# Scan stage of a two-layer network: GpSimd's passes given to ScalarE and VectorE, the softplus given to GpSimd, and a new order of every engine's items

**Trace summary.** How to read it: one execution, slowest core, us unless ns; L and a number is a source line. 1 busy time by engine, 2 the same in 40 slices (tenths; PEclk the granted TensorE clock), 3 DMA queues, 4 the chain that set the end, 5 groups by cost and what they waited for, 6 DMA issues and landing times. The chain is left out here.

```text
span 5310.3 us, 106195 instructions
## 1 busy us (share of the span) xinstructions
PE 4839.3 (91%) x34549; PEld 2570.3 (48%) x34549; DVE 4303.8 (81%) x6792; ACT 3169.3 (60%) x5747; POOL 1456.1 (27%) x1065
## 2 busy tenths in 40 slices
PE   6769999999999999999999599996999999857998
PEld 4623333333333333333333477774656665555666
DVE  5769999999999999999999588876988898882000
ACT  2428888888888888888888122322445444432111
POOL 1101111111111111111111333333666665643233
PEclk8969999999999999999999799997889989857999
DMA  5931222211222212222212211111000000044442
GB/s 163 331 57 35 50 53 42 52 41 38 52 53 42 50 39 41 52 53 42 48 40 39 78 36 48 36 48 51 19 20 26 19 19 20 23 172 145 137 157 98
DMA packets 236412, 339.97 MB, mean 64 GB/s; under 512 B 60119, under 2 KB 169938, under 8 KB 227132
## 3 DMA queue, kind: packets, MB, share of 16 engines
q1 hardware_dynamic: 219744, 275.39, 21.4%
q0 software_dynamic: 16192, 58.43, 3.1%
HBM read 205.62 MB, written 136.18 MB: 64 GB/s over the span
## 5 line engine op out<-in xcount | busy, mean ns | idle before, releaser
L693 DVE TENSOR_REDUCE at_mxp<-at_ps_m 128x2 f32<-128x1024 f32 x2092 | 2525.7, 1222 | 80.9 <-PE at_ps_m L746 60.7
L666 ACT ACTIVATE at_prob<-at_ps_s 128x512 f32<-128x512 f32 x4100 | 2228.3, 596 | 317.6 <-PE at_ps_s L736 270.5
L756 PE MATMUL at_ps_o<-at_prob,at_vs 128*32 128x256 f32 x16384 | 1311.8, 392 | 14.0 <-ACT at_osum L672 14.0
L736 PE MATMUL at_ps_s<-at_qs,at_ks 51*128 51x512 f32 x4100 | 1035.3, 499 | 2.6 <-ACT at_prob L666 2.6
L746 PE MATMUL at_ps_m<-at_ks,at_qs 49*128 49x512 f32 x4184 | 856.9, 405 | 68.5 <-DMA at_ks<-t_parts 53.1
L736 PEld LDWEIGHTS at_ps_s<-at_qs,at_ks 51*128 51x128 f32 x4100 | 384.3, 183 | 852.0 <-ACT at_prob L666 851.5
L756 PEld LDWEIGHTS at_ps_o<-at_prob,at_vs 128*32 128x32 f32 x16384 | 322.9, 108 | 775.2 <-ACT at_prob L666 388.2
L563 POOL TENSOR_TENSOR at_total<-at_total,at_minus 128x16 f32<-128x16 f32 x65 | 189.6, 2917 | 1126.1 <-DMA at_total<-at_osum 1126.1
L746 PEld LDWEIGHTS at_ps_m<-at_ks,at_qs 49*128 49x128 f32 x4184 | 403.3, 189 | 92.4 <-DMA at_ks<-t_parts 53.5
L2305 ACT ACTIVATE ex_hid<-ex_ps_h,ex_b 128x512 f32<-128x512 f32 x128 | 88.0, 687 | 389.0 <-PE ex_ps_h L2321 389.0
L1496 DVE SCALAR_TENSOR_TENSOR sc_cv<-sc_xc,sc_conv_w,sc_cv 128x512 f32<-128x512 f32 x255 | 265.3, 1072 | 20.6 <-issue 6.6
(11 more groups left out here) (304 smaller groups left out, 6199.6 us busy)
## 6 DMA issues: line engine op xcount, KB each, us to landing
t_parts<-pr_parts SPq DMA_DIRECT2D x64, 512.0 KB, 6.4
ex_w<-in_fw SPq DMA_DIRECT2D x32, 1024.0 KB, 7.5
at_qs<-t_parts SPq DMA_DIRECT2D x102, 256.0 KB
at_ks<-t_parts SPq DMA_DIRECT2D x102, 256.0 KB
t_buf<-at_blank POOLq DMA_DIRECT2D x64, 384.5 KB, 3.2
at_vs<-t_v SPq DMA_DIRECT2D x17, 1024.0 KB, 4.8
ex_rest<-t_buf SPq DMA_DIRECT2D x16, 1026.0 KB, 5.1
t_v<-pr_vaug SPq DMA_DIRECT2D x64, 256.0 KB, 5.6
```

The costliest lines, as they stand in the source:

```text
L666: nc.scalar.activation(prob[0 if up is None else (t + 1) % 2][:, j, :], ps_s[bank][:, :], ACT.Exp).then_inc(s_read, 1)
L693: nc.vector.tensor_reduce(out[:, s4, k + i, 2 * pair:2 * pair + 2], ps_m[i][:, :, :], AX.X, ALU.max).then_inc(mx_read, 1)
L736: nc.tensor.matmul(ps_s[bank][:, :], ks[s][a:a + QROWS, j // 2, t1 * P:(t1 + 1) * P], qs[s][a:a + QROWS, j // 2, c * T:(c + 1) * T], start ...
L756: last = nc.tensor.matmul(ps_o[32 * j:32 * j + 32, q0:q1], vs[s][:, t, 32 * j:32 * j + 32], prob[t % 2][:, j, q0:q1], start=(t == 0 and ha ...
```

**Timings so far.**

- median of 3 runs: 5316.94 us (5313.96 to 5324.16)
- the profiled execution: 5311.8 us, span 5310.3 us
- TensorE busy, whole span: 4839.3 us (91%)
- VectorE busy: 4303.8 us (81%)
- ScalarE busy: 3169.3 us (60%)
- GpSimd busy: 1456.1 us (27%)
- granted TensorE clock, mean: 0.93

**Computes.**

```python
xc = x.reshape(b, c, CHUNK, h, p); Bc, Cc = ...; dtc = softplus(...)
dA = dtc * A
cum = jnp.cumsum(dA, axis=2)
seg = cum[:, :, :, None, :] - cum[:, :, None, :, :]
decay = jnp.where(tri[None, None, :, :, None], jnp.exp(seg), 0.0)
scores = jnp.einsum('bcin,bcjn->bcij', Cc, Bc)
att = scores[..., None] * decay * dtc[:, :, None, :, :]
y_intra = jnp.einsum('bcijh,bcjhp->bcihp', att, xc)
decay_to_end = jnp.exp(cum[:, :, -1:, :] - cum)
states = jnp.einsum('bcln,bclh,bclhp->bchpn', Bc, dtc * decay_to_end, xc)
new = carry * dec[:, :, None, None] + st          # over the chunks
y_inter = jnp.einsum('bcln,bclh,bchpn->bclhp', Cc, jnp.exp(cum), prev_states)
# then y = y_intra + y_inter + D * x, times silu(z), RMS norm, output projection, residual
```

**Change tried.** GpSimd no longer makes the segment masks (ScalarE does, one head at a time with the step as the scale), nor the inputs weighted for the state and the skip term. ScalarE makes the input times the step, and the input times D, one head at a time straight from PSUM, in place of a copy; VectorE weights the keys (btw) instead of the inputs for the state product, which is one product for each head instead of one for all. The carried outputs take in the skip term, again for each head. The running sums of all four sub-blocks are made at once (cum). The softplus is computed by GpSimd. The first norm is two fused passes on VectorE, the output weights are multiplied by the batch's gate vector once in a batch (wob), the residual is added by VectorE in the next turn, and each of the norms has its own buffers. The rotation of the banks and the order of the items of all four engines within a turn are new. The diff is cut to its core.

```diff
-A_TURN = (["cum1", "seg1", "xT1", "ct4", "ct0", "ct1"]
-          + ["gT0", "cum2", "seg2", "xT2", "out0", "ct2", "ct3", "dt"]
-          + ["gT1", "cum3", "seg3", "xT3", "out1", "z0", "z1"]
-          + ["gT2", "cum0", "seg0", "xT0", "out2", "z2", "z3", "gT3", "uT0", "uT1", "out3"])
-A_FIRST = ["uT0", "uT1", "ct4", "ct0", "ct1", "ct2", "ct3", "dt", "z0", "z1", "z2", "z3", "vT0", "vT1", "cum0", "seg0", "xT0"]
+A_TURN = (["xT1", "dt", "seg1", "ct4", "ct0", "seg2", "ct1", "xT2", "ct2", "z0", "gT0", "xT3", "ct3", "z1", "seg3", "out0"]
+          + ["gT1", "cum", "seg0", "z2", "out1", "z3", "gT2", "uT0", "uT1", "gT3", "out2", "out3", "xT0"])
...
-                def weigh_inputs(i, s):
-                    pool.wait_ge(xdt_done, i * SUB + s + 1)
-                    nc.gpsimd.tensor_tensor(xde[s % 2][:, :, :], xdt[s % 2][:, :, :], over_h(ex[s % 2][:, 1, :]), ALU.mult).then_inc(xde_done, 1)
-                    nc.gpsimd.tensor_tensor(xd[s % 2][:, :, :], xtok[s % 2][:, :, :], over_h(dvec[:, :]), ALU.mult)
...
+                def softplus_argument(n):
+                    pool.wait_ge(ez_done, n + 1)
+                    nc.gpsimd.tensor_tensor(zp[:, :, :], ez[:, :, :], twos[:, :, :], ALU.add)
                     pool.drain()
+                    nc.gpsimd.tensor_tensor(zq[:, :, :], zp[:, :, :], mone[:, :, :], ALU.pow)
                     pool.drain()
+                    nc.gpsimd.tensor_tensor(zq[:, :, :], zq[:, :, :], ez[:, :, :], ALU.mult)
                     pool.drain()
+                    nc.gpsimd.tensor_tensor(zw[:, :, :], zq[:, :, :], zq[:, :, :], ALU.mult)
+                def softplus_series(n, h):
                     pool.drain()
+                    nc.gpsimd.tensor_scalar(zp[:, :, :], zw[:, :, :], 1.0 / 17, None, ALU.mult)
+                    for k in range(15, 1, -2):
+                        pool.drain()
+                        nc.gpsimd.tensor_scalar(zp[:, :, :], zp[:, :, :], 1.0 / k, None, ALU.add)
+                        pool.drain()
+                        nc.gpsimd.tensor_tensor(zp[:, :, :], zp[:, :, :], zw[:, :, :], ALU.mult)
+                    pool.drain()
+                    nc.gpsimd.tensor_scalar(zp[:, :, :], zp[:, :, :], 1.0, 2.0, ALU.add, ALU.mult)
+                    pool.drain()
+                    nc.gpsimd.tensor_tensor(zp[:, :, :], zp[:, :, :], zq[:, :, :], ALU.mult)
+                    pool.drain()
+                    nc.gpsimd.tensor_tensor(dts[h][:, :, :], zp[:, :, :], vpos[:, :, :], ALU.add)
+                    pool.drain()
+                    nc.gpsimd.tensor_tensor(dA[h][:, :, :], dts[h][:, :, :], a_neg[:, :].unsqueeze(1).to_broadcast([P, SUB, NH]), ALU.mult).then_inc(dA_done, 1)
...
+                def gate(i, h, s, old):
                     pool.wait_ge(y_read, i * SUB + s + 1)
-                    nc.gpsimd.tensor_tensor(xd[s % 2][:, :, :], xd[s % 2][:, :, :], ysum[s % 2][:, :, :], ALU.add)
-                    pool.drain()
-                    nc.gpsimd.tensor_tensor(g[s % 2][:, :], xd[s % 2][:, :, :].rearrange("p h c -> p (h c)"), sz[h][:, s, :], ALU.mult).then_inc(g_done, 1)
+                    nc.gpsimd.tensor_tensor(g[s % 2][:, :], ysum[s % 2][:, :, :].rearrange("p h c -> p (h c)"), sz[h][:, s, :], ALU.mult).then_inc(g_done, 1)
...
+                def centre(h):
+                    for s in range(SUB):
+                        nc.vector.scalar_tensor_tensor(xh[:, s, :], xin[h][:, s, :], mv1[:, s, 0:1], g_front[:, 0, :], ALU.subtract, ALU.mult)
+                def spread(n):
+                    dve.drain()
+                    dve.wait_ge(r1_done, n + 1)
+                    for s in range(SUB):
+                        nc.vector.scalar_tensor_tensor(xh[:, s, :], xh[:, s, :], rstd1[:, s:s + 1], g_front[:, 1, :], ALU.mult, ALU.add)
...
+                def key_weights(turn, i, h, s):
                     r = s % 2
                     dve.wait_ge(sc_done, i * SUB + s + 1)
                     nc.vector.tensor_tensor(sm[r][:, :], ps_sc[:, 0:P], upper[:, :], ALU.mult)
-                    nc.vector.tensor_copy(btok[r][:, :], ps_sc[:, P:P + NS]).then_inc(sc_read, 1)
-                    dve.wait_ge(a_out, place(turn, f"xT{s}")[0] + 1)
-                    nc.vector.tensor_tensor(xdt[r][:, :, :], xtok[r][:, :, :], over_h(dts[h][:, s, :]), ALU.mult).then_inc(xdt_done, 1)
-                    dve.drain()
+                    if s == 0:
+                        dve.wait_ge(a_out, place(turn, "cum")[0] + 1)
+                    nc.vector.tensor_tensor(btw[r][:, :, :], ps_sc[:, P:P + NS].unsqueeze(1).to_broadcast([P, NH, NS]),
+                                            ex[h][:, 1, s, :].unsqueeze(2).to_broadcast([P, NH, NS]), ALU.mult).then_inc(sc_read, 1)
+                def attention_weights(turn, i, s):
+                    r = s % 2
+                    dve.drain()
+                    dve.wait_ge(a_out, place(turn, f"seg{s}")[0] + 1)
                     nc.vector.tensor_tensor(att[r][:, :, :], decay[r][:, :, :], sm[r][:, :].unsqueeze(1).to_broadcast([P, NH, P]), ALU.mult).then_inc(att_done, 1)
...
+                def carried_outputs(i, h, s, skip, old):
                     r = s % 2
-                    heads = lambda t: t[:, :].rearrange("p (h c) -> p h c", h=NH)
+                    dve.wait_ge(a_out, skip + 1)
+                    if old:
+                        dve.wait_ge(g_done, i * SUB + s - 1)
                     dve.wait_ge(in_done, i * SUB + s + 1)
-                    nc.vector.tensor_tensor(ysum[r][:, :, :], heads(ps_in), over_h(ex[r][:, 0, :]), ALU.mult).then_inc(in_read, 1)
+                    for k in range(NH):
+                        last = nc.vector.scalar_tensor_tensor(ysum[r][:, k, :], ps_in[:, k * HP:(k + 1) * HP], ex[h][:, 0, s, k:k + 1], xd[r][:, k, :], ALU.mult, ALU.add)
+                    last.then_inc(in_read, 1)
...
+                        carried_outputs(i, h, 0, skip0, old)
+                        key_weights(turn, i, h, 1)
+                        spread(i + 2)
+                        step_sizes(turn, i + 1)
+                        next_state(i, h, 0, False)
+                        conv_tail(1 - h, c == CPB - 1)
+                        attention_weights(turn, i, 1)
+                        own_outputs(i, 0)
+                        second_variance()
+                        carried_outputs(i, h, 1, place(turn, "xT1")[0], old)
+                        key_weights(turn, i, h, 2)
+                        next_state(i, h, 1, False)
+                        convolve(turn, 1 - h, 0)
+                        own_outputs(i, 1)
...
+                def segment_mask(n, h, s, used):
+                    act.wait_ge(dA_done, n + 1)
+                    if used is not None:
+                        act.wait_ge(a_done, used + 1)
+                    for k in range(NH):
+                        last = nc.scalar.activation(segm[s % 2][:, k, :], lower[:, :], ACT.Copy, scale=dA[h][:, s, k:k + 1])
+                    last.then_inc(seg_set, 1)
...
+                def skip_inputs(turn, n, h, s, old):
+                    bank = take(turn, f"xT{s}")
+                    if old:
+                        act.wait_ge(in_read, n * SUB + s - 1)
+                    for k in range(NH):
+                        nc.scalar.activation(xdt[s % 2][:, k, :], bank[:, k * HP:(k + 1) * HP], ACT.Copy, scale=dts[h][:, s, k:k + 1])
+                    for k in range(NH):
+                        last = nc.scalar.activation(xd[s % 2][:, k, :], bank[:, k * HP:(k + 1) * HP], ACT.Copy, scale=dvec[:, k:k + 1])
+                    last.then_inc(a_out, 1)
...
+                        skip_inputs(turn, i, h, 1, old)
+                        steps(turn)
+                        segment_mask(i, h, 3, place(turn, "seg1")[0])
+                        decays(turn, i, 1, old)
+                        conv_inputs(turn, 1 - h, 4)
+                        conv_inputs(turn, 1 - h, 0)
+                        decays(turn, i, 2, True)
                         step_exp(i + 1)
+                        conv_inputs(turn, 1 - h, 1)
+                        skip_inputs(turn, i, h, 2, True)
+                        conv_inputs(turn, 1 - h, 2)
+                        gate_squares(i, h, 0)
+                        gates(turn, 1 - h, 0)
+                        gated_columns(turn, 0)
+                        skip_inputs(turn, i, h, 3, True)
+                        conv_inputs(turn, 1 - h, 3)
+                        gates(turn, 1 - h, 1)
+                        decays(turn, i, 3, True)
+                        segment_mask(i + 1, 1 - h, 0, place(turn, "seg2")[0])
+                        projected(turn, h, 0)
+                        gated_columns(turn, 1)
+                        sums(turn, 1 - h)
...
+                def sums(turn, i, h):
+                    bank = into(turn, "cum")
                     pe.wait_ge(dA_done, i + 1)
                     for k, m in enumerate((upper, lower, ones)):
```

(131 more changed lines are left out.)

425 lines of the change are left out of this document (185 added, 240 removed).

**Predicted.** TensorE was taken as the bound, VectorE close behind; with TensorE's work about 53 us plus remaining hand-overs, a turn was put at 55.4 us, 2.9 less, 46 us over 16 turns: 5317 - 46 = 5271 us, between 5205 and 5335.

**Effect.** The kernel after the change takes 5182.39 us (median of 4 runs, 5172.53 to 5192.39), the kernel before 5315.45 us (median of 4, 5305.12 to 5324.16). The profiled execution has a span of 5171.0 us.

A forecast was written before the change was run, and what follows sets the result against it.

The forecast's parts named there:

- TensorE's time for its work: TensorE in a scan turn: its work was put at about 53 us after the change, remaining hand-overs coming on top.
- more weight loads: State product on TensorE: loading weights for four heads instead of once, a cost for which 6 us was allowed.
- Sums, at most 32 us: Running sums on TensorE, twelve small products a turn to three: some 57 us in mixed clock removed, at most 32 fast.
- the wait for GpSimd's inputs, 46: TensorE's state product waits 46.0 us for GpSimd's weighted inputs; ScalarE and VectorE were to make its operands instead.
- A turn of 58.3 us: Scan turn before the change, from the state group's 256 runs between 3695.1 and 4627.6 us.
- TensorE's 90.49 of 100 us: TensorE's busy time in the 100 us window before the change, on which it was called the bound.
- hand-overs: What is left of TensorE's time in the scan, as TensorE and VectorE run items in fixed order; some were to remain.
- VectorE's relief: VectorE in the scan: loses input products, 49.1 us, softplus, some 65, mask time, 30; gains about 41 and 45; falls to about 48 a turn.
- The mask product: On VectorE, 1839 ns and overlapping GpSimd's passes: it may shorten by 0.5 us, 30 us in all.
- The other way, ScalarE as the new bound: Rival: busier ScalarE, emptying four shared banks in fixed order, holds TensorE 1.5 us longer each turn; 5341 us; chance of slower 0.17.
- as estimated (30 to 40): ScalarE's time a turn in the scan: 48 more narrow operations at 0.27 us each, from 30 to 40 us, below TensorE.

**Why the prediction was wrong.**

The direction was right and the size was not: 46 us were forecast, 133 were measured (5315 to 5182 us). The main cause of the measured gain is that TensorE, which bounds the scan, now has work for 98.3% of the time where it had 93.2%, and runs at the full clock more often, 0.97 against 0.91. Split with windows of 1 us, the stretch from the first to the last product with the carried state lost 126 us: 49 of idle time, 49 of low clock and 28 of work at full clock. Two things carry this, each shown by taking it back alone: with the three scan products of a sub-block side by side again in TensorE's order the kernel took 5248 us, and with the running sums again in twelve products of 4 columns it took 5247 us, both about 65 us more than the kernel after.

- **TensorE's time for its work, "about 53 us a turn", was mis-sized, and this is the step that failed: it had no term for the clock.** TensorE was measured busy for 50.4 us a turn, against 55.3 before, 4.9 us less. The prediction had reckoned 1.6 us less (2 us of sums, less 0.4 us for more weight loads), and at full clock the work did fall by only 1.8 us a turn. The other 3.1 us are clock: over the scan the lower level cost 80 us before and 31 after. The profile before had told of one, 0.90 in the window that was read. TensorE: Matmul & The Clock Gate of the Trainium skill, section "Part 1: The HAM clock gate", has two levels, 1.2 and 2.4 GHz; the trace agrees, with 0.50 and 1.00 in windows of two to four microseconds. In the trace the clock fell behind spells of some 2 us without work and, with TensorE busy all the time, behind runs of products of 4 columns.
- **The sum left out part of what it had listed, and its base was a little off.** Sums, at most 32 us, and the wait for GpSimd's inputs, 46, less 6 for weight loads, are up to 72 us; only 46 were forecast, and no row was given for holding back the other 26. A turn of 58.3 us came from dividing by 16 a stretch of 63 intervals, which is 15.75 turns: it is 59.2. And TensorE's 90.49 of 100 us already were 52.8 us of a turn of 58.3, so that 53 us of work after the change was no reduction at all. The two terms themselves were sound: work and idle time together fell by 77 us.
- **The running sums were priced by their own time.** At most 32 us had been put down for nine products of twelve. Put back, they cost 64 us: 31 us of products, so that this price was right, and 31 us of lower clock. Only part of that clock lay right behind the sums; the clock didn't fall behind each group of them. In the kernel before the same edit was worth only 16 us, because 37 us of idle time came in its place.
- **The wait for GpSimd's weighted inputs, 46.0 us, was seen rightly, and the idle time fell by 49 us.** But it wasn't the wait as such. With the state product moved behind it in the kernel before, the wait went to the mask product and the kernel took 5330 us. Without GpSimd's two passes for the weighted and the skip inputs the kernel before took 5285 us beside 5322, and with the wide sums on top 5314 us, with no engine full. What took the idle time away is the new order on top of the new split: in it TensorE has up to seven other items between the carried and the own product of a sub-block, where there were none. With these products side by side again, idle time was back at 55 us of the 61, with VectorE busy for only 73%. The prediction spoke of the fixed order only as what makes hand-overs, and kept 2.4 us of them in each turn for certain; 0.8 us a turn is left.
- **VectorE's relief was too small in the sum, and mattered less than one would think.** It went from 52.7 to 39.9 us a turn (89% of 59.2, 78% of 51.1), where 48 had been forecast. The mask product fell by 1.1 us, not 0.5, and the convolution, of which the prediction said nothing, from 1081 to 812 ns. In the kernel before all 64 mask products overlapped a wide GpSimd pass, and 36 of them started within 0.02 us of the weighting pass. SBUF — State Buffer of the Trainium skill, section "Who interferes with whom", says that a VectorE instruction with two SBUF inputs contends with a GpSimd instruction that reads SBUF; the trace agrees, with 692 ns for the mask product at the median of the kernel after and 1575 ns at the median of the kernel before. But nine unused wide GpSimd passes in each turn of the kernel after left it at 5191 us, against 5171 with small ones: VectorE, at 85%, still had room.
- **The other way, ScalarE as the new bound, did not come.** Its busy time went from 29.5 to 39.3 us a turn, as estimated (30 to 40), and TensorE's only wait of size in the new scan is for GpSimd's gating product, 11.6 us in ten waits.

What stays open: how the idle time and the clock that the order saved divide between TensorE's order and that of the other three engines, since only TensorE's was put back, among the new orders of the others; whether the old split of the work could do as well in the new order; and whether contention costs the kernel after anything, since the two runs on it, 20 us apart, have intervals that overlap.

**What to carry to other kernels.**

Where TensorE is the bound and the page shows a granted clock under 1, the clock is a term of the sum: look with windows of a few microseconds for what stood ahead of each fall, an idle spell or a run of narrow products, and price the fall with it. The scan has eight step products of 4 columns left in each turn, and two thirds of its remaining falls stand behind them; another shape for them was not tried. Where several engines run fixed orders in a loop and two are at 89 to 93%, as here, taking work or a wait from one mostly moved the wait; distance in the order between an item and the result that it needs took the idle time away, and only in the kernel with the new order did work taken from the bound engine count in full. So a part that was worth 16 us alone was worth 64 us beside another one.

**What the runs showed of the hardware that was not expected.**

- The clock fell behind products of 4 columns with TensorE busy 2.00 of each 2.00 us. Behind three times eight records of them it ran at 0.50, and eight records of 128 columns took 1.94 us instead of 1.14. It did not fall behind each such group: it did behind five of ten that it reached at full clock and without a long idle spell. In the kernel after eight of the 12 falls between 3700 and 4500 us stood behind the eight step products.
- A 128x512 product of two SBUF operands on VectorE took 691 ns at the least and about 1.57 us when it started together with a GpSimd pass of 1.04 us; each of the 64 of the kernel before ended 0.54 to 0.56 us behind a wide pass, also the 16 that took 2.68 us beside one of 2.97 us. A GpSimd power of 128x4 elements, 1.11 us long, did nothing of the kind: the convolution stayed at 816 ns.
- A power of 128x16 elements took GpSimd 2.91 us, and its other operations on 128x16, of which the softplus has some twenty, 0.22 to 0.53 us each at the mean in the kernel after.
